# Non-local stage: two row halves of x side by side, all theta projected before the chunks, first chunk's maxima first

### What is the reference?

```python
def _L0_conv_ref(x, w_theta, b_theta, w_phi, b_phi, w_g, b_g, w_out, b_out):
    xf = x.reshape(b, n, c)                       # n = 56*56 = 3136, c = 64
    theta = einsum('bnc,cd->bnd', xf, w_theta) + b_theta      # d = 32
    phi   = einsum('bnc,cd->bnd', xf, w_phi) + b_phi
    g     = einsum('bnc,cd->bnd', xf, w_g) + b_g
    f = softmax(einsum('bnd,bmd->bnm', theta, phi), axis=-1)
    y = einsum('bnm,bmd->bnd', f, g)
    return x + (einsum('bnd,do->bno', y, w_out) + b_out)
```

### What was edited?

`x_in` holds a tile of the upper and a tile of the lower half of the image side by side, so that one transpose of 128 x 128 turns both, and `xT` has channels of the upper half in partitions 0 to 63, of the lower half in 64 to 127. Projections and values take one row half of TensorE each, and go to different banks. The biases of theta and phi are added by ScalarE at the eviction instead of through a row of ones; the bias of g is put into the output weights. All theta is projected in the head. A(0, .) comes first; of the eight A jobs of chunk 1 that were in the head, four stand behind R(0) and four beside the units. The last key tile is padded to 128.

```diff
-X_FIRST = 8
-X_PARTS = (2, 4)
+X_FIRST = 4
+X_PARTS = (4, 6)
...
     for u in range(2):
-        queue.dma_start(dst[ROW * u:ROW * u + ROW, 0:X_FIRST, :], pixel(u, 0, ROW, X_FIRST)).then_inc(first, 16)
...
+        for h in range(2):
+            queue.dma_start(at(u, h, 0, X_FIRST), pixel(u, HALF * h, ROW, X_FIRST)).then_inc(first, 16)
+    for u in range(2):
+        for h in range(2):
+            many = HALF - X_FIRST - (u and h)
+            queue.dma_start(at(u, h, X_FIRST, many), pixel(u, HALF * h + X_FIRST, ROW, many)).then_inc(rest, 16)
...
-    early = [("T", 0), ("T", 1), ("P", (THETA, 0)), ("P", (PHI, 0))]
-    AHEAD = 2
-    for c in range(1, QC):
-        early += [("T", c + 1)] * (c + 1 < QC) + [("P", (PHI, c))] + [("A", (0, c - 1, t)) for t in range(PER)]
-        early += [("G", c // 2 - 1)] * (c % 2 == 0) + [("P", (THETA, 1))] * (c == 2)
-        early += [("A", (1, c - QC + AHEAD, t)) for t in range(PER)] * (c >= QC - AHEAD)
-    early += [("A", (0, QC - 1, t)) for t in range(PER)] + [("G", 3), ("R", 0)]
+    both = lambda which, j: [("P", (which, LOW, j)), ("P", (which, HIGH, j))]
+    tiles = lambda w, ts=range(PER): [("A", (0, w, t)) for t in ts]
+    early = [("T", 0)] + both(THETA, 0) + both(PHI, 0)
+    for j in range(NJ - 1):
+        early += tiles(2 * j) + [("T", j + 1)] + tiles(2 * j + 1, range(2)) + both(PHI, j + 1) + tiles(2 * j + 1, range(2, PER))
+        early += both(THETA, j) if j else []
+    early += tiles(QC - 1) + [("G", 0)] + both(THETA, NJ - 1) + [("G", 1)]
+    FILL_AT = len(early)
+    early += [("R", 0)] + [("A", (1, 0, t)) for t in range(PER)]
+    AHEAD = 1
+    MORE = 4
...
-        if c + 2 < QC:
-            beside[first + 2].append(("P", (THETA, c + 2)))
...
-        WARMING, WARM_AT_P, WARM_AT_R = 10, 3, 6
+        WARMING, WARM_AT_P, WARM_AT_A, WARM_AT_R = 10, 3, 3, 3
...
             load_rows(sp, x_in, x, x_first, x_rest)
+            sp.dma_start(bias[:, :], biases).then_inc(bias_in, 16)
             load_later(sp)
...
-                    for k in range(PER):
-                        mm = pe.transpose(bank[0:C, k * P:(k + 1) * P], x_in[:, m * PER + k, :], ident[:, :])
+                    for k in range(jt(m)):
+                        t = TG * m + k
+                        mm = pe.transpose(bank[:, k * P:(k + 1) * P], x_in[:, t, :, :].rearrange("p h c -> p (h c)"), ident[:, :])
...
-                    mm = pe.matmul(bank[:, 0:NQ], w8[:, 4 * which:4 * which + 4, :].rearrange("p i d -> p (i d)"), xT[:, c * NQ:(c + 1) * NQ], start=True, stop=True)
+                    mm = pe.matmul(bank[:, 0:jw(j)], w8[C * h:C * h + C, 4 * which:4 * which + 4, :].rearrange("p i d -> p (i d)"), xT[C * h:C * h + C, j * NQ:j * NQ + jw(j)], start=True, stop=True)
...
-                    for t in tiles:
-                        mm = pe.matmul(bank[0:KT[t], (t - tiles[0]) * D:(t - tiles[0] + 1) * D], xT[:, t * P:t * P + KT[t]], wg[:, :], start=True, stop=True)
+                    for k in range(max(len(low), len(high))):
+                        if k < len(low):
...
+                            mm = pe.matmul(ps[0:keys, BANKS[n][0], k * D:(k + 1) * D], xT[0:C, t * P:t * P + keys], wg[0:C, :], start=True, stop=True)
...
+                        if k < len(high):
...
+                            mm = pe.matmul(ps[0:KT[t], BANKS[n][1], k * D:(k + 1) * D], xT[C:2 * C, col:col + KT[t]], wg[C:2 * C, :], start=True, stop=True)
...
             pe.wait_ge(warm_ready, 1)
-            warming(WARMING)
-            for n in range(2):
+            warming(WARMING, Y_BANK)
+            side_job(0)
+            warming(WARM_AT_P, Y_BANK)
+            for n in range(1, 5):
                 side_job(n)
-            warming(WARM_AT_P)
-            for n in range(2, len(early) - 1):
+            warming(WARM_AT_A, Y_BANK)
+            for n in range(5, FILL_AT):
                 side_job(n)
             scores(0)
-            free(Y_BANK)
-            warming(WARM_AT_R)
-            side_job(len(early) - 1)
-            pe.wait_ge(wo_in, 16)
+            free(R_BANK)
+            warming(WARM_AT_R, R_BANK)
+            for n in range(FILL_AT, len(early)):
+                side_job(n)
             less_maxima(0)
...
             act.dma_start(wo[:, :, :], w_out).then_inc(wo_in, 16)
+            act.wait_ge(bias_in, 16)
...
-                    act.activation(projected[which][:, c * NQ:(c + 1) * NQ], bank[:, 0:NQ], ACT.Copy).then_inc(act_out, 1)
+                    which, h, j = m
+                    at = HALF * h + NQ * j
+                    act.activation(projected[which][:, at:at + jw(j)], bank[:, 0:jw(j)], ACT.Identity, bias=bias[:, which:which + 1]).then_inc(act_out, 1)
```

More of the change, by code:

```diff
@@ L42, in wait_for, with nonlocal_stage @@
         engine.wait_ge(signal, value)
-X_FIRST = 8
-X_PARTS = (2, 4)
+X_FIRST = 4
+X_PARTS = (4, 6)
 def load_rows(queue, dst, x, first, rest):
-    ROW, NT = 64, H // 2
+    ROW, HALF = 64, H // 4
     pixel = lambda u, t, rows, tiles: bass.AP(x.tensor, x.offset + (2 * t + u) * W * C, [[C, rows], [2 * W * C, tiles], [1, C]])
+    at = lambda u, h, t, tiles: dst[ROW * u:ROW * u + ROW, t:t + tiles, h, :]
     for u in range(2):
-        queue.dma_start(dst[ROW * u:ROW * u + ROW, 0:X_FIRST, :], pixel(u, 0, ROW, X_FIRST)).then_inc(first, 16)
[L55 to L61, removed]
+        for h in range(2):
[4 more added lines that the diff above has]
+            queue.dma_start(at(u, h, X_FIRST, many), pixel(u, HALF * h + X_FIRST, ROW, many)).then_inc(rest, 16)
+    queue.dma_start(dst[ROW:ROW + W, HALF - 1:HALF, 1, :], pixel(1, 2 * HALF - 1, W, 1)).then_inc(rest, 16)
+    queue.dma_start(dst[ROW + W:2 * ROW, HALF - 1:HALF, 1, :], pixel(0, 0, ROW - W, 1)).then_inc(rest, 16)
+def nonlocal_stage(nc, signals, x, w_both, w_g, w_out, biases, identity, ident, tokens, later):
     D = w_both.shape[2]
@@ L77, in nonlocal_stage @@
     UNITS = QC * PAIRS
-    G_PARTS = [range(0, 7), range(7, 14), range(14, 20), range(20, NK)]
+    HALF, HT = N // 2, NT // 2
+    TG = 4
+    NJ = -(-HT // TG)
+    jt = lambda j: min(TG, HT - TG * j)
+    jw = lambda j: jt(j) * TT
+    G_LOW = [range(0, 7), range(7, HALF // P + 1)]
+    G_HIGH = [range(HALF // P + 1, HALF // P + 8), range(HALF // P + 8, NK)]
     PIECES = 3
@@ L93, in nonlocal_stage, with windows @@
     THETA, PHI = 0, 1
-    early = [("T", 0), ("T", 1), ("P", (THETA, 0)), ("P", (PHI, 0))]
-    AHEAD = 2
-    for c in range(1, QC):
-        early += [("T", c + 1)] * (c + 1 < QC) + [("P", (PHI, c))] + [("A", (0, c - 1, t)) for t in range(PER)]
-        early += [("G", c // 2 - 1)] * (c % 2 == 0) + [("P", (THETA, 1))] * (c == 2)
-        early += [("A", (1, c - QC + AHEAD, t)) for t in range(PER)] * (c >= QC - AHEAD)
-    early += [("A", (0, QC - 1, t)) for t in range(PER)] + [("G", 3), ("R", 0)]
+    LOW, HIGH = 0, 1
+    both = lambda which, j: [("P", (which, LOW, j)), ("P", (which, HIGH, j))]
[9 more added lines that the diff above has]
+    MORE = 4
+    def windows(which, first, last):
+        return [("P", (which, h, j)) for h in (LOW, HIGH) for j in range(NJ)
+                if HALF * h + NQ * j < last and HALF * h + NQ * j + jw(j) > first]
     beside = [[] for _ in range(UNITS + 1)]
@@ L103, in nonlocal_stage @@
     for n in range(UNITS):
-        many = 3 if n % PAIRS >= PAIRS - 2 else 2
+        many = 3 if n % PAIRS >= PAIRS - 2 or n < MORE else 2
         beside[n], ahead = ahead[:many], ahead[many:]
@@ L119, in nonlocal_stage @@
     R_BANK = 5
-    BANK = [R_BANK if n == len(early) - 1 else n % 8 if n < len(early) else SIDE_BANKS[(n - len(early)) % 3] for n in range(len(JOBS))]
+    A_BANKS = (5, 6, 7, 3, 4)
+    EARLY_BANKS = {("T", j): (0,) for j in range(NJ)}
+    EARLY_BANKS.update({("P", (which, h, j)): (1 + h,) for which in (THETA, PHI) for h in (LOW, HIGH) for j in range(NJ)})
+    EARLY_BANKS.update({("A", (0, w, t)): (A_BANKS[(w * PER + t) % 5],) for w in range(QC) for t in range(PER)})
+    EARLY_BANKS.update({("P", (PHI, LOW, 0)): (3,), ("P", (PHI, HIGH, 0)): (4,), ("G", 0): (2, 3), ("G", 1): (2, 3), ("R", 0): (R_BANK,)})
+    EARLY_BANKS.update({("P", (THETA, LOW, NJ - 1)): (0,), ("P", (THETA, HIGH, NJ - 1)): (1,)})
+    EARLY_BANKS.update({("A", (1, 0, t)): (bank,) for t, bank in enumerate((3, 6, 4, 7))})
+    BANKS = [EARLY_BANKS[job] if n < len(early) else (SIDE_BANKS[(n - len(early)) % 3],) for n, job in enumerate(JOBS)]
+    BANK = [banks[0] for banks in BANKS]
     place = {job: n for jobs in beside for n, job in enumerate(jobs)}
@@ L135, in nonlocal_stage @@
         ident_b = sb("ident_b", [P, P], BF16)
[L136 to L142, removed]
+        w8 = sb("w_both", [2 * C, 8, D])
+        wg, wo, bias = sb("wg", [2 * C, D]), sb("wo", [P, 2, C + 1]), sb("bias", [P, 3])
+        x_in = sb("x_in", [P, HT, 2, C])
+        xT = sb("xT", [2 * C, HALF])
+        projected = [sb("theta", [P, N]), sb("phi", [P, NK * P])]
         less, ones_b = sb("less", [LESS, N], BF16), sb("ones_b", [LESS, P], BF16)
```

(123 more changed lines are left out.)

### What does the profiler show before the change?

How to read it: one execution, slowest core, us unless ns; L and a number is a source line. 1 busy time by engine, 2 the same in 40 slices (tenths; PEclk the granted TensorE clock), 3 DMA queues, 4 the chain that set the end, 5 groups by cost and what they waited for, 6 DMA issues and landing times. The chain is left out here.

```text
span 814.6 us, 16539 instructions; the slowest of 8 cores (800.1 to 814.6 us)
## 1 busy us (share of the span) xinstructions
PE 651.7 (80%) x7032; PEld 378.9 (47%) x7033; DVE 492.3 (60%) x739; ACT 337.2 (41%) x666; POOL 255.7 (31%) x177
## 2 busy tenths in 40 slices
PE   8999999999997887999774836877676777696474
PEld 3543333343335666766542523543344443365452
DVE  3377666666567777999947463275374275464535
ACT  2234444444454448666412415226515216522223
POOL 5037675675682002898820010020001020000200
PEclk7599999999998999999987957789897789898697
DMA  3200000000000000000000000000000000000001
GB/s 68 71 1 2 2 1 1 2 1 1 2 1 1 2 2 1 3 3 3 2 2 1 1 1 0 2 1 1 1 1 1 1 1 1 1 1 1 2 1 40
DMA packets 13488, 4.66 MB, mean 6 GB/s; under 512 B 11624, under 2 KB 13417, under 8 KB 13417
## 3 DMA queue, kind: packets, MB, share of 16 engines
q1 hardware_dynamic: 12973, 3.41, 2.0%
q10 hardware_dynamic: 444, 0.21, 0.1%
HBM read 2.81 MB, written 0.80 MB: 4 GB/s over the span
## 5 line engine op out<-in xcount | busy, mean ns | idle before, releaser
L400 DVE TENSOR_REDUCE nl_part<-nl_banks 112x1 f32<-112x448 f32 x196 | 111.4, 617 | 72.9 <-PE nl_banks L213 72.2
L465 POOL TENSOR_TENSOR nl_added<-nl_added,nl_probs 128x448 f32<-128x448 f32 x112 | 127.2, 1136 | 40.7 <-DVE nl_nmax_cols L414 23.1
L371 ACT ACTIVATE nl_probs<-nl_banks 128x448 f32<-128x448 f32 (+1 forms) x175 | 85.8, 541 | 87.9 <-PE nl_banks L264 87.6
L213 PE MATMUL nl_banks<-nl_phi,nl_theta 32*112 32x448 f32 x392 | 111.0, 626 | 1.5 <-DVE nl_part L400 1.5
L255 PE MATMUL nl_banks<-nl_theta,nl_phi 32*128 32x448 f32 (+1 forms) x350 | 90.3, 570 | 0.0
L976 POOL TENSOR_TENSOR nodes<-tri_area,tri_v2s 128x1792 f32<-128x1792 f32 x20 | 79.9, 4036 | 15.5 <-ACT tri_area L814 8.8
L976 DVE TENSOR_TENSOR tri_area<-tri_area,tri_banks 128x1792 f32<-128x1792 f32 x36 | 71.0, 2012 | 3.8 <-ACT tri_banks L880 2.2
L1589 POOL TENSOR_TENSOR gat_sq<-tokens 128x896 f32<-128x896 f32 x3 | 5.0, 1681 | 166.0 <-DVE tokens L1682 166.0
L1344 PE MATMUL gat_banks<-gat_gather,nodes 64*64 64x49 f32 (+1 forms) x896 | 30.3, 293 | 27.5 <-PEq L523 14.1
L213 PEld LDWEIGHTS nl_banks<-nl_phi,nl_theta 32*112 32x112 f32 x392 | 35.8, 184 | 27.9 <-DVE nl_part L400 16.6
L1358 PE MATMUL gat_banks<-gat_xg,gat_wqk 128*128 128x480 f32 (+3 forms) x96 | 46.0, 610 | 3.1 <-DVE gat_z L1628 3.1
(11 more groups left out here) (250 smaller groups left out, 1181.3 us busy)
## 6 DMA issues: line engine op xcount, KB each, us to landing
out_dram<-fft_Y SPq DMA_DIRECT2D x8, 98.0 KB
gat_wvp<-in_graph_wvp_dram SPq DMA_DIRECT2D x2, 192.0 KB
nl_x_in<-in_x_dram SPq DMA_DIRECT2D x1, 320.0 KB
nl_x_in<-in_x_dram SPq DMA_DIRECT2D x1, 304.0 KB
nl_x_in<-in_x_dram SPq DMA_DIRECT2D x2, 128.0 KB, 4.0
gat_wqk<-in_graph_wqk_dram SPq DMA_DIRECT2D x1, 256.0 KB
fft_tab<-in_dft_dram SPq DMA_DIRECT2D x1, 146.0 KB, 2.1
tri_wo<-in_L_conv_Wo_dram SPq DMA_DIRECT2D x8, 8.0 KB
```

The source lines that it names most:

```text
L213: mm = pe.matmul(bank[0:TT, 0:NQ], projected[THETA][r:r + D, q:q + TT], projected[PHI][r:r + D, kc * NQ:(kc + 1) * NQ], start=True, stop=True)
L371: act.activation(probs[0:KT[m], i % PROBS, :], ps[0:KT[m], S_BANKS[i % 4], 0:NQ], ACT.Exp).then_inc(probs_ready, 1)
L400: dve.tensor_reduce(part[:, t, kc:kc + 1], ps[0:TT, BANK[n], 0:NQ], AX.X, ALU.max).then_inc(dve_out, 1)
L465: pool.tensor_tensor(to, probs[:, tile_of(c, 0) % PROBS, :] if m == 1 else to, probs[:, tile_of(c, m) % PROBS, :], ALU.add).then_inc(adds_ ...
```

### How long did it take before?

| what | value |
|---|---|
| time, median of 3 runs | 814.53 us (811.73 to 814.54) |
| time of the profiled execution | 817.06 us |
| span of its slowest core (core 2) | 814.6 us |
| spans of the 8 cores | 800.1 to 814.6 us |
| TensorE busy / VectorE / ScalarE, core 2 | 651.7 / 492.3 / 337.2 us |
| granted TensorE clock from 12 to 42 us: core 0 / core 2 | 0.94 / 0.51 |
| the same from 50 to 150 us: core 0 / core 2 | 0.98 / 1.00 |
| TensorE busy from 50 to 150 us, core 2 | 98.45 us |
| GpSimd busy from 42 to 50 us: core 0 / core 2 | 7.14 / 0.00 us |

### Did it help?

Slower: a run takes 0.79% more time than it did.

The changed kernel is slower: the ratio of its time to that of the kernel before is 1.0079, with a 95% interval of 1.0043 to 1.0115 (medians 821.1 us and 811.73 us of nine runs each). The quotient of the two medians is 1.0115, the upper end of that interval; the nine times of the kernel before spread from 810.43 to 820.26 us. The profiled execution took 822.1 us, with a slowest core of 819.9 us. The next fence is the cores view of the changed kernel: span and mean granted clock of each core. It answers to the earlier trace rows. Before, five of the eight cores ended within 805.1 us; now none does, and the slowest ones have the lowest mean clock.

The account below looks back on a forecast made before the run. TensorE was taken to bound the head, core 2 to set the time. Low clock: 16.5 + 2.3 - 4 = 14.8 us; full clock: 8 + 2.3 - 4 = 6.3 us from 805; both near 800, likeliest 803, range 795 to 811.

Parts of the forecast that it names:

- The head is bound by TensorE: Head: fewer transposes, projections, values instructions and A jobs save 16.5 us at core 2's clock, some 8 us at full clock.
- a bound of 28 reductions: Head: VectorE's 28 reductions, 17.2 us at 616 ns, bound it from below at some 32 us.
- The two row halves run at once: Head: projections on both row halves together, nine of 1.70 us becoming seven pairs' worth, 11.9 us, saving 3.4 us.
- The late bias costs 4 us: Start of head: ScalarE evicts nothing before the bias lands behind all of x, about 11 us; 4 us lost.
- The chunks gain 2.3 us: Chunks: five projections of about 0.85 us go, eight A jobs of about 1.9 us come; 2.3 us gained.
- The low clock may come on more cores: Head: TensorE idles while the bias is awaited, so more cores may get the low clock; no size given.
- The way to the slower side: Head: row halves not at once, theta adds 8.5 us, values save nothing; 817 us; slower by over 0.5%, chance 0.08.

### Why the forecast of a faster kernel was wrong

The change was forecast to bring 814.5 us down to 803 us, and made the kernel 0.8% slower (interval 0.4 to 1.2%). The main cause is TensorE's clock: in the changed kernel it falls to its lower level at the end of the head and is low for part or most of chunk 0, the first 448 queries, on every core. That costs 3.4 to 10.8 us: chunk 0 takes 31.0 to 38.4 us, and with ten instead of three warming matmuls (dense matmuls whose results nobody reads) in front of it 27.6 us on all cores. The second cause is the bias, which is transferred behind all of x and which ScalarE awaits before its first eviction: issued early, it alone brought the ratio from 1.0079 to 1.0012. With both mended the kernel took 0.9925 of the time before, still only about half of the forecast gain, as the head also gave back less than forecast.

Point by point:

- **The head is bound by TensorE, so that work saved there is time saved: 16.5 us at low clock, 8 us at full.** This step failed. In the kernel before, VectorE set the end of the head: its last 20 reductions ran back to back for 10.71 us on core 2 and on core 0 alike (the two rows below), and TensorE, done with values and first scores beside them, waited about 1 us for the last one. On the four cores before whose head kept full clock the head ended (eviction of R(0), the turned maxima of chunk 0) at 39.4 to 39.6 us; in the changed kernel with the bias early it ended at 37.2 to 39.7 us, so at most 2.4 us earlier and not 8. From the first to the last reduction it became 5.4 us shorter (23.7 to 18.3 us), and VectorE's busy time in that stretch fell by 4.3 us (19.7 to 15.4), the eight reductions that moved into chunk 0. Against this the first reduction came 1.3 us later, and values and theta, now behind the last A job (scores whose maxima VectorE reduces), put 1.8 us more between the last reduction and R(0). TensorE's time still counts too: every transpose done twice put 1.1 us of work behind the first eviction, and 0.8 us showed. The prediction did name a bound of 28 reductions, and then added the savings up as if it weren't there. It took 616 ns for each; by the busy time of the same row, 36.3 us for 65, they are 0.56 us each and 15.6 us in all, and 15.4 us were measured.

```profile
39.27 10.71 DVE L400 TENSOR_REDUCE nl_part<-nl_banks 112x1 f32<-112x448 f32 x20 [5.04 <-PE nl_banks L213]
```

```profile
25.59 10.71 DVE L400 TENSOR_REDUCE nl_part<-nl_banks 112x1 f32<-112x448 f32 x20 [1.61 <-PE nl_banks L213]
```

- **The two row halves run at once.** Right. At the lower clock one window of a projection took 1.70 us before; two windows, one to each half, took 1.74 us after, as the row below shows (changed kernel, timeline of core 6). This agrees with what the Trainium skill, TensorEngine Tiling (Array Packing), section Key Properties, says of tiles: they load weights and multiply independently of each other. The same page of the Trainium skill, section PSUM Bottleneck, warns that tiling speeds up TensorE but not the emptying of PSUM; VectorE's reductions out of PSUM, which fill 15.4 of 18.3 us of the changed head, agree.

```profile
13.57 1.74 PE L232 MATMUL nl_banks<-nl_xT,nl_w_both 64*128 64x448 f32 x4
```

- **The late bias costs 4 us, with ScalarE starting at about 11 us.** Right in mechanism and start: 10.7 to 11.3 us, against 6.5 to 8.0 before. Issued early it brought the maxima forward by 3.1 us on the mean of the cores, a little less than forecast.
- **The chunks gain 2.3 us: five projections of theta go at 0.85 us each, eight A jobs come for 1.9 us.** Mis-sized twice. Without a window of theta beside it a later chunk takes 28.65 instead of 28.94 us, 0.3 us less, and 1.1 us for the four later chunks that lost one. Chunk 0 lost one too, and with its eight A jobs it is still 3.1 us longer at full clock (27.6 against 24.4 us). So the sum is a loss of 2.0 us.
- **The low clock may come on more cores.** It was named and given no price, and by size this is the step that failed most: 3.4 to 10.8 us. It came on all eight cores, and in chunk 0 instead of the head. The prediction took the low clock of core 2's head (0.51 from 12 to 42 us, against 0.94 on core 0) as a fixed property from which the change would buy time; in the changed kernel the heads kept their clock from about 16 us on, and chunk 0 lost it. Before, the clock dipped near the end of the head on most cores too, but on the four cores whose head kept its clock it was full again at R(0); only core 1 had it low to about 54 us, and its chunk 0 took 30.0 us. The change also cut the warmings ahead of R(0) from six to three, which the prediction does not count; no run tried six.
- **The way to the slower side** (row halves not at once, 817 us) had the right sign for a wrong reason.

The account of the slowest core, from landmark to landmark, is: R(0) 8.8 us earlier (51.85 to 43.03), chunk 0 14.0 us longer (24.42 to 38.41), the rest of the stage 2.1 us shorter, and so 3.0 us later at the end of the stage. For a core on low clock the forecast was 12.5 us less for the head (16.5 less 4 for the bias) and 2.3 us less for the chunks. The head missed this by 3.7 us, the chunks by 15 us, of which 10.8 us are the low clock of chunk 0. Of the 2.1 us, 1.1 us are the later chunks; the 1.0 us behind R(6), the last of these steps, are within what the cores of one kernel differ by there (32.0 to 33.7 us). The remaining 2.3 us of the 5.3 us between the two profiled spans lie in the stages behind, which the change doesn't touch; they were not examined.

In front of R(0), TensorE now has values, theta, scores and warmings to do after the last A job. On core 0 before, the eviction of R(0) started 2.1 us behind the start of the last cast; in the changed kernel 4.0 to 6.2 us.

Ahead of the fall at the end of the changed head, TensorE ran the values (32 moving columns each), with recorded waits of 0.29 us for ScalarE in front of both of their groups on core 6. The Trainium skill, TensorE: Matmul & The Clock Gate, section A second HAM failure mode: psum-queue depth-cycling, describes a kernel in which short idle times between groups of matmuls make the clock swing; the fall behind the values is in line with that. That the values bring the fall is not shown: on core 0 before, values at 14.75 and 21.67 us, with no recorded wait in front of them, had no fall behind them. What no run settles is why the clock then stayed low for up to 27 us of chunk 0, with TensorE recorded as busy throughout, when the same work holds the full clock once it has it.

### What carries over to other kernels?

Before saved work on an engine is counted as time, ask which engine sets the end of that stretch and what the moved work costs where it goes. Here VectorE's last 20 reductions set it for 10.71 us, and most of what the head gained between its first and last reduction (4.3 of 5.4 us) was eight reductions that came back in chunk 0. A constant that is awaited by the first eviction belongs in front of the bulk transfers (3.1 us here). After such an edit, look at the granted clock in the stretches behind it on every core, and try a few dense filler matmuls there: with the bias early, seven more of them took the ratio from 1.0012 to 0.9925.

### What was not expected of the hardware?

- The lower clock outlasted the values behind which it fell: it was low from about 37 to 70 us on the slowest core, of which 46 to 70 us with TensorE recorded as busy for all 24 us. With ten warming matmuls instead of three ahead of R(0), the clock was full from about R(0) on, on all eight cores of three kernels, and chunk 0 took 27.6 us on each. Why it stays low with three is open.
- Spreading the values among the A jobs made things worse (1.5% slower than the kernel before, against 0.8%): the clock fell ahead of the last six A jobs and the maxima came some 10 us later.
